# Edge network of a GNN kernel: the derivative projected per edge before the sums, and a boundary fetch moved

## The chip, the cores and the metric

One core of a Trainium2 chip runs the whole program. The metric is the device time of one execution in microseconds. The kernel before took 9272.82 us (median of 3 runs, 9271.57 to 9283.72).

## The reference

Four graph layers run over 6,250 nodes and 106,250 directed edges sorted by destination. The change lies in the third, which is the gradient of an energy with respect to the node features:

```python
def get_H(xx):
    z = xx @ W_fc.T
    e = sigmoid(concat([z[src], z[dst]]) @ W_attn.T)
    w = exp(e - segment_max(e, dst)[dst])
    h = segment_sum(w / segment_sum(w, dst)[dst] * z[src], dst)
    h1 = segment_sum((h @ W_encK.T + b_encK)[src], dst)
    K = mlp3(h1, ...)                                       # tanh, relu, linear
    ue = (h @ W_p1.T + b_p1)[src] + (h @ W_p2.T + b_p2)[dst]
    U = mlp3(ue, ...)                                       # per edge, 64 wide
    return sum(segment_sum(K[src] * U, dst))
dHdx = grad(get_H)(x)
x = x + dHdx @ J.T - dHdx @ D.T
```

Per edge the derivative with respect to `ue` (64 numbers) goes to the source node through W_p1 and to the destination node through W_p2, in both cases down to 32 numbers.

## The kernel before

Edges lie in 128 partitions of 832, in source order for the edge network, which takes them in 26 steps of 32 edges per partition. In a step VectorE spreads the source's rows along its run of edges with scans, adds the destination's rows (fetched by GpSimd, 832 indirect fetches), ScalarE and TensorE go up and down the network, and VectorE forms the derivative, keeps it per edge (64 numbers) and scans it together with the hidden row (128 features) into sums by source. GpSimd then puts each edge's derivative in destination order (832 indirect puts). Behind the 35th group of 16 puts it fetches the ends of the source sums; after the last put 26 steps sum the rows by destination. While GpSimd puts, VectorE weighs pieces of the dense matrix ahead of the gradient's way back. TensorE brings both sums down to 32 numbers per node only after they are complete. Earlier, while GpSimd still sorts the edges with 832 puts, it fetches one boundary term of attention behind the 768th.

Of the kernel before, what the change touches and what calls it, by code (L numbers as in the profile page):

```python
# [78 lines left out]
def build(nc, x_in, src_in, dst_in, src_t_in, w_in, weights_in, vectors_in, out):  # L79
    ctx = ExitStack()  # L80
    with ctx:
# [242 lines left out]
        for n, at in (("hsum", 16000), ("mean", 17664)):  # L324
# [8 lines left out]
        UX, UOUT = region(0, 4096), region(20480, 4096)  # L333
        UXP, UM = ([region(a + b * 4096, 4096) for b in range(2)] for a in (4096, 12288))
        UT, UHB = region(24576, 2048), region(26624, 2048)
        UG2 = [region(a, 2048) for a in (28672, 41188)]
        packB = [region(30720 + b * 512, 512) for b in range(2)]
        UDR = [region(37092 + b * 2048, 2048) for b in range(2)]
        MASKS = [bank[4 + b][:, 0:16 * CJ] for b in range(2)]
        DTURN = [bank[6], bank[7]]  # L340

        HD = region(0, 2 * HALF)
        HFM, COUNT64S = region(19200, HALF), region(22400, HALF)
        DFM1, DFM2, DD = region(16000, HALF), region(12800, HALF), region(37092, HALF)
        GK = region(24000, QUARTER)
        DX = [region(37092 + b * 2048, 2048) for b in range(2)]
        DM, DOUT = [region(41188, 2048), region(34148, 2048)], [region(19200, 2048), region(32100, 2048)]
# [14 lines left out]
                "hx_split", "a_made", "ka_made", "hd_made", "gk_made", "gk_split", "gk_whole", "dh_made", "dd_made", "b_made",  # L362
# [14 lines left out]
        ALIAS_AT, XK_AT, GK_AT, HD_AT = 768, 15, 42, 34  # L377
# [12 lines left out]
        for name, _, _ in PRODUCTS:  # L390
# [1315 lines left out]
        def _(dve):  # L1706
# [332 lines left out]
            begin(dve, carry[:], *MASKS, wide=16)  # L2039
# [12 lines left out]
            for k in range(2 * IT):  # L2052
# [777 lines left out]
```

## Time and profile before

| | |
|---|---|
| median of the timed runs | 9272.82 us |
| profiled execution | 9278.92 us, span 9275.3 us |
| busy PE / DVE / ACT / POOL | 51% / 50% / 30% / 59% |
| POOL puts `xd`, 832 | 832.4 us busy, 1000 ns mean, 256.3 us idle between |
| POOL fetches of the destination's rows, 832 | 946.5 us busy, 1138 ns mean, 1068.1 us idle before |
| DVE scans L646, 494 | 591.4 us busy, 1263 ns mean |

The span is that of the profiled execution. PE is TensorE, DVE VectorE, ACT ScalarE, POOL GpSimd, SP the DMA issuer SyncE. Busy shares are over the whole span; many engines take turns. An arrow `<-` behind an idle time names what ended it.

### The profile page before, as it was taken

To read this page: it belongs to the slowest core of one execution; us is meant where nothing else is said; L and a number is where in the kernel's file an instruction comes from. 1 tells how busy PE (TensorE), PEld (TensorE's weight loads), DVE (VectorE), ACT (ScalarE), POOL (GpSimd) and SP (SyncE) were. 2 spreads that over 40 slices of the span, in tenths; PEclk is the share of its full clock that TensorE was granted. 3 is DMA by queue.
4 is the path that set the end of the run, shared out by engine and by line. 5 is a ranking of instruction groups with operands and counts; after the bars stand their busy time and mean duration, and the time that the engine had idled before them with its cause. 6 is when DMAs were issued, how large, how long until landed. Compare 5 with 4: busy or idle time off the path is not lost.

```text
span 9275.3 us, 76989 instructions
## 1 busy us (share of the span) xinstructions
PE 4767.8 (51%) x27764; PEld 2560.8 (28%) x27764; DVE 4598.6 (50%) x6056; ACT 2825.6 (30%) x2202; POOL 5455.3 (59%) x5420
## 2 busy tenths in 40 slices
PE   1000007999357777765467656344440004618976
PEld 0000006888112222221122222244440003412333
DVE  6789747777100000000398960388885531247760
ACT  0111110000000000000298950266666740247740
POOL 5777777777777777777720017688877777520000
PEclk6555555555578999987698975666665557859986
DMA  9876216444499999999599999455559976949877
GB/s 237 310 284 220 57 49 147 151 151 148 181 415 406 415 407 407 415 407 415 190 281 258 288 204 377 137 205 204 207 197 345 377 278 217 351 162 337 317 260 295
DMA packets 1253055, 2482.87 MB, mean 268 GB/s; under 512 B 567207, under 2 KB 868714, under 8 KB 1221274
## 3 DMA queue, kind: packets, MB, share of 16 engines
q1 hardware_dynamic: 1046906, 2154.99, 65.1%
q0 software_dynamic: 187136, 170.29, 6.9%
q10 hardware_dynamic: 18720, 153.79, 4.3%
q8 instruction: 170, 2.79, 0.1%
q14 instruction: 123, 1.01, 0.0%
HBM read 1645.76 MB, written 750.94 MB: 258 GB/s over the span
## 4 chain that ended last, share of the span: by engine, by line
POOL 55%; issue 18%; PE 8%; ACT 6%; DMA 6%; ACTq 4%; DVE 2%; DVEq 1%; SPq 0%; POOLq 0%
POOL arena L492 18%; POOL xd L495 9%; POOL cells_w L495 9%; POOL cells_c L495 9%; POOL sorted L495 8%; PE ps L1135 5%; DMA arena<-cells_c 4%; ACT arena L1112 3%; ACTq L1111 3%; ACT arena L1110 2%; PE ps L961 1%; ACTq L2359 1%; PE ps L1250 1%; POOL xq L495 1%; POOL xk L495 1%
## 5 line engine op out<-in xcount | busy, mean ns | idle before, releaser
L751 PE MATMUL ps<-arena 128*64 128x458 f32 (+2 forms) x7252 | 1327.8, 645 | 652.7 <-DMA arena<-cells_w 649.6
L492 POOL DMA_INDIRECT arena<-t_a,arena x832 | 946.5, 1138 | 1068.1 <-DMA t_a<-arena 814.9
L1135 PE MATMUL ps<-arena 128*33 128x400 f32 x6336 | 1139.5, 514 | 301.6 <-DVE arena L1130 294.6
L495 POOL DMA_INDIRECT sorted<-arena x832 | 858.7, 1032 | 286.1 <-issue 286.1
L495 POOL DMA_INDIRECT cells_c<-arena x832 | 810.9, 975 | 295.0 <-issue 295.0
L495 POOL DMA_INDIRECT xd<-arena x832 | 832.4, 1000 | 256.3 <-issue 253.2
L495 POOL DMA_INDIRECT cells_w<-arena x832 | 813.4, 978 | 280.8 <-issue 280.8
L492 POOL DMA_INDIRECT arena<-t_kv,idx x832 | 825.9, 993 | 258.7 <-issue 253.2
L778 DVE COPY carry<-ps 64x128 f32<-64x128 f32 (+1 forms) x5 | 1.5, 295 | 1837.4 <-PE ps L751 1837.4
L751 PEld LDWEIGHTS ps<-arena 128*64 128x64 f32 (+1 forms) x7252 | 430.2, 146 | 1531.0 <-issue 866.9
L1135 PEld LDWEIGHTS ps<-arena 128*33 128x33 f32 x6336 | 362.7, 113 | 1076.0 <-issue 635.9
L1648 ACT ACTIVATE norm_cols<-norm_cols 128x1 f32<-128x1 f32 x5 | 1.0, 203 | 2097.8 <-DVE norm_cols L1630 2097.8
L1124 DVE TENSOR_TENSOR arena<-arena 128x1600 f32<-128x1600 f32 x304 | 553.5, 1821 | 163.6 <-DMA arena<-cells_turned 127.8
L1359 PE MATMUL ps<-arena 128*128 128x50 bf16 x832 | 72.5, 220 | 1046.4 <-DVE arena L1347 1046.4
L646 DVE TENSOR_TENSOR_SCAN arena<-ps,arena 128x512 f32<-128x512 f32 (+2 forms) x494 | 591.4, 1263 | 7.6
L1130 DVE SCALAR_TENSOR_TENSOR arena<-arena 128x1600 f32<-128x1600 f32 x304 | 555.0, 1826 | 25.4 <-issue 1.7
L1112 ACT ACTIVATE arena<-arena,half 128x1600 f32<-128x1600 f32 x304 | 495.4, 1630 | 21.8 <-issue 1.1
L1458 PE MATMUL ps<-arena,packT 128*128 128x50 f32 x1664 | 428.2, 408 | 0.0
L1458 PEld LDWEIGHTS ps<-arena,packT 128*128 128x128 f32 x1664 | 427.9, 331 | 0.0
L883 PE MATMUL ps<-ident,arena 128*64 128x128 f32 x300 | 21.8, 318 | 760.9 <-DVEq L209 760.1
L961 PE MATMUL ps<-arena 128*64 128x400 f16 x1568 | 279.0, 506 | 248.0 <-DMA arena<-cells_c 227.8
L1110 ACT ACTIVATE arena<-arena,a_src 128x1600 f32<-128x1600 f32 x196 | 316.3, 1614 | 107.3 <-DVEq L209 51.6
(541 smaller groups left out, 9146.7 us busy)
## 6 DMA issues: line engine op xcount, KB each, us to landing
arena<-cells_w SPq DMA_DIRECT2D x245, 3200.0 KB, 26.1
arena<-cells_c SPq DMA_DIRECT2D x294, 800.0 KB, 5.4
arena<-cells_turned SPq DMA_DIRECT2D x200, 800.0 KB, 8.6
cells_w<-arena SPq DMA_DIRECT2D x49, 3200.0 KB
weighed_cells<-arena SPq DMA_DIRECT2D x92, 1600.0 KB, 14.3
arena<-weighed_cells SPq DMA_DIRECT2D x92, 1600.0 KB, 9.9
cells_c<-arena SPq DMA_DIRECT2D x50, 1600.0 KB
cells_turned<-arena SPq DMA_DIRECT2D x100, 800.0 KB, 5.3
```

Source lines behind the costliest of these rows:

```text
L492: return pool.indirect_dma_start(dst, None, table, bass.IndirectOffsetOnAxis(ap=index, axis=0))
L495: return pool.indirect_dma_start(table, bass.IndirectOffsetOnAxis(ap=index, axis=0), source, None)
L646: dve.tensor_tensor_scan(to[:, piece], mask[:, 0:n * CJ], buf[:, piece], 0.0, ALU.mult, ALU.add)
L751: mm = pe.matmul(bank[base + k][g * f:(g + 1) * f, 0:m], rows_of, tile[:, g * width + at:g * width + at + m], start=first, stop=last, skip ...
L961: mm = pe.matmul(bank[(4 if i == 0 else 0) + c][64 * g:64 * g + 64, 0:400], pieces, moving[:, a:a + 400], start=first, stop=last, skip_gro ...
L1110: act.activation(tanh[b], piece_of(OTHER[name][phase], h), ACT.Tanh, bias=own[:, t:t + 1])
L1111: act.drain()
L1112: last = act.activation(expo[b], tanh[b], ACT.Exp, scale=0.5, bias=half[:])
L1124: last = dve.tensor_tensor(expo[b], expo[b], piece_of(counts_of(name, p), h), ALU.mult)
L1130: dve.scalar_tensor_tensor(tanh[b], tanh[b], -1.0, expo[b], ALU.add, ALU.mult).then_inc(S["weighed"], 1)
L1135: last = pe.matmul(bank[4 * h + c][64 * kind:64 * kind + 33, 0:400], own[:, t, :], moving[:, 400 * c:400 * c + 400], start=t == 0, stop=do ...
L1458: pe.matmul(to[:, 0:NT], packT[k % 2][:, i * P:(i + 1) * P], snap[k % 2][:, i * NT:(i + 1) * NT], start=True, stop=True, skip_group_check= ...
```

## The change

The weights of both projections are laid in one block-diagonal tile `WD`, and TensorE multiplies every edge's derivative with it, so that 32 + 32 numbers per edge remain: one half is summed by source with the 64 hidden features (96 in place of 128), the other is kept, put and summed by destination (32 in place of 64). The spread row's sum is turned before the tanh and stays turned on the way down, which is one matmul of 512 columns per quarter. Source-only copies move between ScalarE and VectorE, the boundary fetch goes from the 768th to the 704th put, the placing of the source rows from the 15th to the 17th group of fetches, and the second gradient pass becomes one addition.

```diff
-        R = {f: dram(f"runs{f}", (EP + 1 + P, f)) for f in (41, 64, 128)}
+        R = {f: dram(f"runs{f}", (EP + 1 + P, f)) for f in (32, 41, 96)}
         XQ, XK = dram("xq", (ER, 32)), dram("xk", (ER, 128))
-        A2E, DE, XD = dram("a2_edges", (EP, 64)), dram("d_edges", (EP, 64)), dram("xd", (EP, 64))
+        A2E, DE, XD = dram("a2_edges", (EP, 64)), dram("d_edges", (EP, 32)), dram("xd", (EP, 32))
...
-        ALIAS_AT, XK_AT, GK_AT, HD_AT = 768, 15, 42, 34
+        ALIAS_AT, XK_AT, GK_AT, HD_AT = 704, 17, 42, 34
...
-        def gradient_pe(pe, source, weight, first):
-
-            if not first:
-                pe.wait_ge(S["fm_taken"], STEP["dhf"])
+        def gradient_pe(pe):
+
             for t in range(NT):
                 to = bank[4 + t // 16][:, t % 16 * 32:t % 16 * 32 + 32]
-                g, at = t // (NT // 2), t % (NT // 2) * P
-                a = slice(64 * g, 64 * g + 64)
-                if t == NT // 2:
-                    last.then_inc(S["group_done"], 1)
-                    groups_done[0] += 1
-                    pe.wait_ge(S["group_done"], groups_done[0])
-                last = pe.matmul(to, source[a, at:at + P], weight[a, :], start=first and t % 16 == 0, stop=not first,
+                pe.matmul(to, SUMS3[0:96, t * P:t * P + P], fold[32][0:96, 0:32], start=t % 16 == 0, stop=False, skip_group_check=True)
+            for k in range(4):
+                n = min(512, QUARTER - 512 * k)
+                last = pe.matmul(bank[4 + k][:, 0:n], ident[:], D_SRC[:, 512 * k:512 * k + n], start=False, stop=True,
                                  skip_group_check=True)
-                if first:
-                    last = pe.matmul(to, SUMS3[0:96, t * P:t * P + P], fold[32][0:96, 0:32], start=False, stop=False,
-                                     skip_group_check=True)
-                elif t % 16 == 15 or t == NT - 1:
-                    last.then_inc(S["fm_made"], 1)
+            last.then_inc(S["fm_made"], 1)
...
+            dve.memset(WD, 0.0)
+            dve.drain()
+            for h in range(2):
+                a = slice(64 * h, 64 * h + 64)
+                for i, weight in enumerate((WD1, WD2)):
+                    dve.tensor_scalar(WD[a, 64 * h + 32 * i:64 * h + 32 * i + 32], weight[a], -1.0, None, ALU.mult)
+            begin(dve, carry[:, 0:FS], *MASKS, wide=16)
 
             def spread_step(k):
 
+                dve.wait_ge(S["prepared"], PREPARED["umlp"] + k + 1)
                 dve.wait_ge(S["umlp_masked"], k + 1)
-                scan(dve, MASKS[k % 2], UXP[k % 2], P, spread_carry, wide=16, goes_on=firsts[k % 2][:])
+                b = k % 2
+                first = by_feature(UXP[b], P)[:, :, 0]
+                dve.scalar_tensor_tensor(first, spread_carry[:, 0:P], firsts[b][:], first, ALU.mult, ALU.add)
                 dve.drain()
-                for u in range(UG):
-                    t = slice(8 * u, 8 * u + 8)
-                    dve.tensor_tensor(rows(UT, 64)[:, t, :], turned(UXP[k % 2], 64, 64)[:, t, :], rows(UG2[k % 2], 64)[:, t, :],
-                                      ALU.add).then_inc(S["umlp_pre"], 1)
+                for at in range(0, 64, 16):
+                    dve.tensor_tensor_scan(GIVEN, MASKS[b], UXP[b][:, (64 + at) * CJ:(80 + at) * CJ], 0.0, ALU.mult, ALU.add)
+                    dve.drain()
+                    dve.tensor_copy(spread_carry[:, 64 + at:80 + at], by_feature(GIVEN, 16)[:, :, CJ - 1])
+                    last = dve.tensor_tensor(rows(UT, 64)[:, :, at:at + 16], turned(GIVEN, 16), rows(UG2[b], 64)[:, :, at:at + 16], ALU.add)
+                    if at == 48:
+                        last.then_inc(S["umlp_spread"], 1)
+                    dve.drain()
+                dve.sem_inc(S[f"free{b}"], 1)
+                for at in range(0, 64, 16):
+                    piece = UXP[b][:, at * CJ:(at + 16) * CJ]
+                    dve.tensor_tensor_scan(piece, MASKS[b], piece, 0.0, ALU.mult, ALU.add)
+                dve.drain()
+                dve.tensor_copy(spread_carry[:, 0:64], by_feature(UXP[b], 64)[:, :, CJ - 1])
+                dve.drain()
+
+            def gate(k, u):
+
+                t = slice(8 * u, 8 * u + 8)
+                dve.wait_ge(S["umlp_relu"], UG * k + u + 1)
+                dve.scalar_tensor_tensor(rows(UHB, 64)[:, t, :], psO[u % 2].rearrange("p (j f) -> p j f", f=64), 0.0,
+                                         turned(UXP[k % 2], 64)[:, t, :], ALU.is_gt, ALU.mult).then_inc(S["umlp_gated"], 1)
+
+            def carry_in(k, f, at):
+
+                first = by_feature(UM[k % 2], f, at)[:, :, 0]
+                dve.scalar_tensor_tensor(first, carry[:, at:at + f], firsts[k % 2][:], first, ALU.mult, ALU.add)
+                dve.drain()
+
+            def sum_features(k, at):
+
+                piece = UM[k % 2][:, at * CJ:(at + 16) * CJ]
+                return dve.tensor_tensor_scan(piece, MASKS[k % 2], piece, 0.0, ALU.mult, ALU.add)
 
             spread_step(0)
+            for u in range(UG):
+                gate(0, u)
             for k in range(2 * IT):
                 b = k % 2
-                slope, hb, dr = rows(UG2[b], 64), rows(UHB, 64), rows(UDR[b], 64)
-                dve.wait_ge(S["umlp_tanh"], UG * (k + 1))
-                dve.scalar_tensor_tensor(slope, rows(UT, 64), -1.0, rows(UT, 64), ALU.mult, ALU.mult)
-                for u in range(UG):
-                    t = slice(8 * u, 8 * u + 8)
-                    dve.wait_ge(S["umlp_relu"], UG * k + u + 1)
-                    dve.scalar_tensor_tensor(hb[:, t, :], turned(UM[b], 64)[:, t, :], 0.0, turned(UXP[b], 64)[:, t, :], ALU.is_gt,
-                                             ALU.mult).then_inc(S["umlp_slope"], 1)
-                dve.drain()
-                if k + 1 < 2 * IT:
+                more = k + 1 < 2 * IT
+                if more:
                     spread_step(k + 1)
+                carry_in(k, 64, 0)
                 for u in range(UG):
                     t = slice(8 * u, 8 * u + 8)
                     dve.wait_ge(S["umlp_down"], UG * k + u + 1)
+                    dve.scalar_tensor_tensor(packT[u % 2][:], TANH_T[b][:, 512 * u:512 * u + 512], -1.0, DOWN, ALU.add,
+                                             ALU.mult).then_inc(S["umlp_taken"], 1)
+                    sum_features(k, 16 * u)
+                    dve.wait_ge(S["umlp_given"], UG * k + u + 1)
                     if u == 0:
                         dve.wait_ge(S[f"d_kept{b}"], CREDIT + 16 * (k // 2))
-                    last = dve.scalar_tensor_tensor(dr[:, t, :], slope[:, t, :], 1.0, DTURN[u % 2].rearrange("p (j f) -> p j f", f=64),
-                                                    ALU.add, ALU.mult)
-                    last.then_inc(S["umlp_taken"], 1)
+                    got = GIVEN.rearrange("p (j f) -> p j f", f=64)
+                    dve.tensor_copy(turned(UM[b], 32, 64)[:, t, :], got[:, :, 0:32])
+                    dve.tensor_copy(rows(UDR[b], 32)[:, t, :], got[:, :, 32:64]).then_inc(S["d_made"], 1)
                 dve.drain()
-                dve.sem_inc(S[f"free{b}"], 1)
-                dve.tensor_copy(turned(UM[b], 64, 64), dr)
+                if more:
+                    gate(k + 1, 0)
+                    gate(k + 1, 1)
+                carry_in(k, 32, 64)
+                for at in (64, 80):
+                    sum_features(k, at)
                 dve.drain()
-                scan(dve, MASKS[b], UM[b], P, carry, wide=16, goes_on=firsts[b][:]).then_inc(S["scanned"], 1)
+                dve.tensor_copy(carry[:, 0:FS], by_feature(UM[b], FS)[:, :, CJ - 1]).then_inc(S["scanned"], 1)
                 dve.drain()
+                if more:
+                    gate(k + 1, 2)
+                    gate(k + 1, 3)
             join_rows_dve(dve, OS)
             carried_dve(dve, "umlp")
             ahead_dve(dve)
-            ends_dve(dve, "umlp", P, bank[7][:, P:2 * P])
+            ends_dve(dve, "umlp", FS, bank[7][:, P:2 * P])
...
+            def turned_dve(k):
 
                 dve.wait_ge(S[f"loaded{k % 2}"], LOADED["dsum"] + LOADS["dsum"] * (k // 2 + 1))
                 if k >= 2:
                     dve.wait_ge(S["dsum_out"], k - 1)
-                dve.tensor_copy(by_feature(DM[k % 2], 32), rows(DX[k % 2], 64).rearrange("p j f -> p f j")[:, 0:32, :])
-
-            half_turned(0)
+                dve.tensor_copy(by_feature(DM[k % 2], 32), rows(DX[k % 2], 32).rearrange("p j f -> p f j"))
+                dve.drain()
+                dve.sem_inc(S[f"free{k % 2}"], 1)
+
+            turned_dve(0)
             for k in range(2 * IT):
                 b = k % 2
                 dve.wait_ge(S["prepared"], PREPARED["dsum"] + k + 1)
-                dve.drain()
-                dve.sem_inc(S[f"free{b}"], 1)
-                scan(dve, DMASK[b], DM[b], 64, carry, goes_on=firsts[b][:]).then_inc(S["scanned"], 1)
+                scan(dve, DMASK[b], DM[b], 32, carry, goes_on=firsts[b][:]).then_inc(S["scanned"], 1)
                 if k + 1 < 2 * IT:
-                    half_turned(k + 1)
+                    turned_dve(k + 1)
                 dve.drain()
             carried_dve(dve, "dsum")
-            ends_dve(dve, "dsum", 64, bank[3])
+            ends_dve(dve, "dsum", 32, bank[3])
             await_ends(dve, "dsum")
-            ready(dve, "dd_made")
-            for k in range(7):
-                dve.wait_ge(S["fm_made"], STEP["DD"] + k + 1)
-                to, got = by_feature_of(DFM2, k, 4)
-                dve.tensor_copy(to, got).then_inc(S["fm_taken"], 1)
             dhf = nodes(DHF, 32)
-            for made, t, got in node_banks("dhf", 32, bank[4:8]):
-                dve.wait_ge(S["fm_made"], made)
-                dve.tensor_copy(dhf[:, t, :], got).then_inc(S["fm_taken"], 1)
+            dve.wait_ge(S["fm_made"], STEP["dhf"] + 1)
+            for k in range(4):
+                t = slice(16 * k, min(16 * k + 16, NT))
+                got = bank[4 + k][:, 0:(t.stop - t.start) * 32].rearrange("p (t f) -> p t f", f=32)
+                last = dve.tensor_tensor(dhf[:, t, :], nodes(D_DST, 32)[:, t, :], got, ALU.add)
+            last.then_inc(S["fm_taken"], 1)
...
+            def tanh_act(k, u):
+                act.wait_ge(S["umlp_turned"], 2 * UG * k + u + 1)
+                if k >= 2:
+                    act.wait_ge(S["umlp_taken"], UG * (k - 2) + u + 1)
+                act.activation(TANH_T[k % 2][:, 512 * u:512 * u + 512], psT[u % 2], ACT.Tanh).then_inc(S["umlp_turned_copied"], 1)
+
+            def relu_act(k, u):
+                act.wait_ge(S["umlp_up"], UG * k + u + 1)
+                act.activation(turned(UM[k % 2], 64)[:, 8 * u:8 * u + 8, :],
+                               psO[u % 2].rearrange("p (j f) -> p j f", f=64), ACT.Relu).then_inc(S["umlp_relu"], 1)
+
+            def square_act(k, u):
+                piece = TANH_T[k % 2][:, 512 * u:512 * u + 512]
+                act.activation(piece, piece, ACT.Square)
+
             def up_act(k):
+                tanh_act(k, 0)
+                tanh_act(k, 1)
+                relu_act(k, 0)
+                tanh_act(k, 2)
+                square_act(k, 0)
+                relu_act(k, 1)
+                tanh_act(k, 3)
+                square_act(k, 1)
+                relu_act(k, 2)
+                relu_act(k, 3)
+
+            def packed_act(k):
                 for u in range(UG):
-                    act.wait_ge(S["umlp_pre"], UG * k + u + 1)
-                    piece = UT[:, 512 * u:512 * (u + 1)]
-                    act.activation(piece, piece, ACT.Tanh).then_inc(S["umlp_tanh"], 1)
-                for u in range(UG):
-                    act.wait_ge(S["umlp_turned"], 2 * UG * k + u + 1)
-                    act.copy(packT[u % 2][:], psT[u % 2]).then_inc(S["umlp_turned_copied"], 1)
-                    act.wait_ge(S["umlp_up"], UG * k + u + 1)
-                    act.activation(turned(UM[k % 2], 64)[:, 8 * u:8 * u + 8, :],
-                                   psO[u % 2].rearrange("p (j f) -> p j f", f=64), ACT.Relu).then_inc(S["umlp_relu"], 1)
+                    act.wait_ge(S["umlp_turned"], 2 * UG * k + UG + u + 1)
+                    if k >= 1:
+                        act.wait_ge(S["umlp_down"], UG * (k - 1) + u + 1)
+                    act.copy(packB[u], psT[u % 2]).then_inc(S["umlp_turned_copied"], 1)
 
             def sums_act(k):
                 b = k % 2
                 act.wait_ge(S["scanned"], SCANNED["umlp"] + k + 2)
                 act.wait_ge(S[f"stored{1 - b}"], STORED["umlp"] + 16 * ((k + 1) // 2))
-                act.copy(rows(UOUT, P), turned(UM[b], P))
+                act.copy(rows(UOUT, FS), turned(UM[b], FS))
                 act.drain()
-                act.dma_start(by_edge(R[P])[:, step(k), :], rows(UOUT, P)).then_inc(S[f"stored{b}"], 16)
+                act.dma_start(by_edge(R[FS])[:, step(k), :], rows(UOUT, FS)).then_inc(S[f"stored{b}"], 16)
 
             source_act(0)
             mask_act(0)
+            mask_act(1)
             source_act(1)
             up_act(0)
+            square_act(0, 2)
+            square_act(0, 3)
+            act.drain()
             for k in range(2 * IT):
                 b = k % 2
-                if k + 1 < 2 * IT:
-                    mask_act(k + 1)
-                for u in range(UG):
-                    act.wait_ge(S["umlp_turned"], 2 * UG * k + UG + u + 1)
-                    act.copy(packB[u % 2], psT[u % 2]).then_inc(S["umlp_turned_copied"], 1)
+                packed_act(k)
                 if k >= 1:
                     sums_act(k - 1)
+                if k + 2 < 2 * IT:
+                    source_act(k + 2)
                 if k + 1 < 2 * IT:
                     up_act(k + 1)
-                act.wait_ge(S["umlp_taken"], UG * (k + 1))
-                act.dma_start(by_edge(DE)[:, step(k), :], rows(UDR[b], 64)).then_inc(S[f"d_kept{b}"], 16)
                 if k + 2 < 2 * IT:
-                    source_act(k + 2)
+                    mask_act(k + 2)
+                if k + 1 < 2 * IT:
+                    square_act(k + 1, 2)
+                    square_act(k + 1, 3)
...
-            def turn(n, source, u):
-
+            def up_turn_pe(k, u):
+
+                n = 2 * UG * k + u
+                pe.wait_ge(S["umlp_spread"], k + 1)
                 if n >= 2:
                     pe.wait_ge(S["umlp_turned_copied"], n - 1)
                 for i in range(4):
-                    last = pe.transpose(psT[u % 2][:, i * P:(i + 1) * P], source[:, (4 * u + i) * P:(4 * u + i + 1) * P], ident[:])
+                    last = pe.transpose(psT[u % 2][:, i * P:(i + 1) * P], UT[:, (4 * u + i) * P:(4 * u + i + 1) * P], ident[:])
                 last.then_inc(S["umlp_turned"], 1)
 
-            def up_pe(k):
-                n = 2 * UG * k
-                for u in range(UG + 1):
-                    if u < UG:
-                        pe.wait_ge(S["umlp_tanh"], UG * k + u + 1)
-                        turn(n + u, UT, u)
-                    if u == 0:
-                        continue
-                    v = u - 1
-                    if UG * k + v >= 2:
-                        pe.wait_ge(S["umlp_relu"], UG * k + v - 1)
-                    pe.matmul(psO[v % 2].rearrange("p (j f) -> p j f", f=64), ones_bf[:],
-                              bias_parts[:].unsqueeze(1).broadcast_to([P, 8, 64]),
-                              start=True, stop=False, skip_group_check=True)
-                    pe.wait_ge(S["umlp_turned_copied"], n + v + 1)
-                    for i in range(4):
-                        last = pe.matmul(psO[v % 2][:, i * P:(i + 1) * P], packT[v % 2][:, i * P:(i + 1) * P],
-                                         weights[:, up:up + P], start=False, stop=True, skip_group_check=True)
-                    last.then_inc(S["umlp_up"], 1)
-
-            def down_pe(k):
-                n = 2 * UG * k + UG
-                for u in range(UG + 1):
-                    if u < UG:
-                        pe.wait_ge(S["umlp_slope"], UG * k + u + 1)
-                        turn(n + u, UHB, u)
-                    if u == 0:
-                        continue
-                    v = u - 1
-                    if UG * k + v >= 2:
-                        pe.wait_ge(S["umlp_taken"], UG * k + v - 1)
-                    pe.wait_ge(S["umlp_turned_copied"], n + v + 1)
-                    for i in range(4):
-                        last = pe.matmul(DTURN[v % 2][:, i * P:(i + 1) * P], packB[v % 2][:, i * P:(i + 1) * P],
-                                         weights[:, down:down + P], start=True, stop=True)
-                    last.then_inc(S["umlp_down"], 1)
-
-            up_pe(0)
+            def up_pe(k, u):
+
+                if UG * k + u >= 2:
+                    pe.wait_ge(S["umlp_gated"], UG * k + u - 1)
+                pe.matmul(psO[u % 2].rearrange("p (j f) -> p j f", f=64), ones_bf[:],
+                          bias_parts[:].unsqueeze(1).broadcast_to([P, 8, 64]),
+                          start=True, stop=False, skip_group_check=True)
+                pe.wait_ge(S["umlp_turned_copied"], 2 * UG * k + u + 1)
+                for i in range(4):
+                    at = 512 * u + i * P
+                    last = pe.matmul(psO[u % 2][:, i * P:(i + 1) * P], TANH_T[k % 2][:, at:at + P], weights[:, up:up + P],
+                                     start=False, stop=True, skip_group_check=True)
+                last.then_inc(S["umlp_up"], 1)
+
+            def down_turn_pe(k, u):
+
+                n = 2 * UG * k + UG + u
+                pe.wait_ge(S["umlp_gated"], UG * k + u + 1)
+                pe.wait_ge(S["umlp_turned_copied"], n - 1)
+                for i in range(4):
+                    last = pe.transpose(psT[u % 2][:, i * P:(i + 1) * P], UHB[:, (4 * u + i) * P:(4 * u + i + 1) * P], ident[:])
+                last.then_inc(S["umlp_turned"], 1)
+
+            def down_pe(k, u):
+
+                pe.wait_ge(S["umlp_taken"], UG * k + u)
+                pe.wait_ge(S["umlp_turned_copied"], 2 * UG * k + UG + u + 1)
+                pe.matmul(DOWN, weights[:, down:down + P], packB[u], start=True, stop=True).then_inc(S["umlp_down"], 1)
+
+            def give_pe(k, u):
+
+                pe.wait_ge(S["umlp_taken"], UG * k + u + 1)
+                pe.wait_ge(S["d_made"], UG * k + u)
+                for i in range(4):
+                    last = pe.matmul(GIVEN[:, i * P:(i + 1) * P], packT[u % 2][:, i * P:(i + 1) * P], WD, start=True, stop=True)
+                last.then_inc(S["umlp_given"], 1)
+
+            up_turn_pe(0, 0)
+            up_turn_pe(0, 1)
+            up_pe(0, 0)
+            up_turn_pe(0, 2)
+            up_pe(0, 1)
+            up_turn_pe(0, 3)
+            up_pe(0, 2)
+            up_pe(0, 3)
             for k in range(2 * IT):
-                down_pe(k)
-                if k + 1 < 2 * IT:
-                    up_pe(k + 1)
-            ends_pe(pe, "umlp", OS, P, bank[7][:, P:2 * P])
+                more = k + 1 < 2 * IT
+                for u in range(UG):
+                    down_turn_pe(k, u)
+                down_pe(k, 0)
+                if more:
+                    up_turn_pe(k + 1, 0)
+                    up_turn_pe(k + 1, 1)
+                give_pe(k, 0)
+                down_pe(k, 1)
+                give_pe(k, 1)
+                down_pe(k, 2)
+                if more:
+                    up_pe(k + 1, 0)
+                    up_turn_pe(k + 1, 2)
+                give_pe(k, 2)
+                down_pe(k, 3)
+                if more:
+                    up_pe(k + 1, 1)
+                    up_turn_pe(k + 1, 3)
+                give_pe(k, 3)
+                if more:
+                    up_pe(k + 1, 2)
+                    up_pe(k + 1, 3)
+            ends_pe(pe, "umlp", OS, FS, bank[7][:, P:2 * P])
...
-            gradient_pe(pe, DFM1, WD1, True)
-            ends_pe(pe, "dsum", OD, 64, bank[3])
-            await_made(pe, "dd_made")
-            to_features_pe(pe, "DD", nodes(DD, 64), 4)
-            gradient_pe(pe, DFM2, WD2, False)
+            gradient_pe(pe)
+            ends_pe(pe, "dsum", OD, 32, bank[3])
...
+            others("a_src", OTHER["back"], (0,))
+            sp.wait_ge(S["fm_made"], STEP["dhf"] + 1)
+            back_sp(sp, range(2, 3))
             await_made(sp, "b_made")
             sp.dma_start(by_node(TB["b33"]), nodes(B33, 33)).then_inc(S["tables_kept"], 16)
-            others("a_src", OTHER["back"])
```

## Rows read from the trace of the kernel before

**Rows 1.** Timeline: start, us, engine, line, operation, count, idle before and its releaser.

```profile
4512.72 0.30 SPq L2722 DMA_DIRECT2D row_a_dst<-last_row  x1
...
4580.56 0.28 DVE L1967 TENSOR_SCALAR joined<-ident,a_dst 128x128 f32<-128x128 f32 x1 [67.91 <-DMA a_dst<-row_a_dst,alias_i]
...
6048.32 2.29 DVE L2056 SCALAR_TENSOR_TENSOR arena<-arena 128x2048 f32<-128x2048 f32 x1
...
6087.11 2.29 DVE L2056 SCALAR_TENSOR_TENSOR arena<-arena 128x2048 f32<-128x2048 f32 x1
```

**Rows 2.** Groups by line, DVE, 5500 to 8000 us: busy, mean ns, idle before.

```profile
L672 DVE TENSOR_TENSOR joined<-joined,ps 128x128 f32<-128x128 f32 x1 | 0.3, 288 | 36.6 <-DMA joined<-runs,join_s 36.6
```

**Rows 3.** Chain that ended last, 8046 to 8367 us: start, us, what.

```profile
8046.37 4.93 DMA arena<-xd
...
8235.80 3.85 DMA runs<-arena
...
8344.78 22.22 DMA arena<-row_a_src
```

More of the change, by code:

```diff
@@ L332, in build @@
         SPILLED = region(25600, 6500)
[L333 to L338, printed above, removed]
+        FS = 96
+        UX, UOUT = region(0, 4096), region(18432, FS * CJ)
+        UXP = [region(4096 + b * 4096, 4096) for b in range(2)]
+        UM = [region(12288 + b * FS * CJ, FS * CJ) for b in range(2)]
+        TANH_T = [region(21504 + b * 2048, 2048) for b in range(2)]
+        UHB = region(25600, 2048)
+        UG2 = [region(a, 2048) for a in (27648, 39140)]
+        packB = [region(29696 + u * 512, 512) for u in range(4)]
+        WD = region(31744, P)
+        UT = region(41188, 2048)
+        UDR = [region(37092 + b * 1024, 1024) for b in range(2)]
         MASKS = [bank[4 + b][:, 0:16 * CJ] for b in range(2)]
-        DTURN = [bank[6], bank[7]]
-        HD = region(0, 2 * HALF)
+        DOWN, GIVEN = bank[6], bank[7]
+        HD = region(0, NT * FS)
         HFM, COUNT64S = region(19200, HALF), region(22400, HALF)
-        DFM1, DFM2, DD = region(16000, HALF), region(12800, HALF), region(37092, HALF)
+        D_SRC, D_DST = region(39140, QUARTER), region(37092, QUARTER)
         GK = region(24000, QUARTER)
-        DX = [region(37092 + b * 2048, 2048) for b in range(2)]
-        DM, DOUT = [region(41188, 2048), region(34148, 2048)], [region(19200, 2048), region(32100, 2048)]
+        DX = [region(37092 + b * 1024, 1024) for b in range(2)]
+        DM, DOUT = [region(41188, 1024), region(34148, 1024)], [region(33124, 1024), region(32100, 1024)]
         DMASK = [ps[:, b * 1024:b * 1024 + 32 * CJ] for b in range(2)]
@@ L2081, in _ @@
             ahead_dve(dve)
-            ends_dve(dve, "umlp", P, bank[7][:, P:2 * P])
+            ends_dve(dve, "umlp", FS, bank[7][:, P:2 * P])
             await_ends(dve, "umlp")
             ready(dve, "hd_made")
-            for name, fm in (("H", HFM), ("D", DFM1)):
-                for k in range(7):
-                    dve.wait_ge(S["fm_made"], STEP[name] + k + 1)
-                    to, got = by_feature_of(fm, k, 7)
-                    dve.tensor_copy(to, got).then_inc(S["fm_taken"], 1)
+            for k in range(7):
+                dve.wait_ge(S["fm_made"], STEP["H"] + k + 1)
+                to, got = by_feature_of(HFM, k, 7)
+                dve.tensor_copy(to, got).then_inc(S["fm_taken"], 1)
             dve.wait_ge(S["rows_read"], 16 * 12)
@@ L2342, in rows_act @@
                 act.wait_ge(S[f"free{b}"], FREE["dsum"] + k // 2 + 1)
-                act.dma_start(rows(DX[b], 64), by_edge(XD)[:, step(k), :]).then_inc(S[f"loaded{b}"], 16)
+                act.dma_start(rows(DX[b], 32), by_edge(XD)[:, step(k), :]).then_inc(S[f"loaded{b}"], 16)
             def before_scan_act(k):
@@ L2349, in before_scan_act @@
                          OD.same[:, k * CJ + 1:(k + 1) * CJ].unsqueeze(1).broadcast_to([P, 32, CJ - 1]))
-                act.copy(firsts[b][:], OD.same[:, k * CJ:k * CJ + 1])
-                act.wait_ge(S[f"loaded{b}"], LOADED["dsum"] + LOADS["dsum"] * (k // 2 + 1))
-                act.copy(by_feature(DM[b], 32, 32), rows(DX[b], 64).rearrange("p j f -> p f j")[:, 32:64, :]).then_inc(S["prepared"], 1)
+                act.copy(firsts[b][:], OD.same[:, k * CJ:k * CJ + 1]).then_inc(S["prepared"], 1)
             def after_scan_act(k):
@@ L2357, in after_scan_act @@
                 act.wait_ge(S[f"stored{b}"], STORED["dsum"] + 16 * (k // 2))
-                act.copy(rows(DOUT[b], 64), turned(DM[b], 64)).then_inc(S["dsum_out"], 1)
+                act.copy(rows(DOUT[b], 32), turned(DM[b], 32)).then_inc(S["dsum_out"], 1)
                 act.drain()
-                act.dma_start(by_edge(R[64])[:, step(k), :], rows(DOUT[b], 64)).then_inc(S[f"stored{b}"], 16)
+                act.dma_start(by_edge(R[32])[:, step(k), :], rows(DOUT[b], 32)).then_inc(S[f"stored{b}"], 16)
             for b in range(STAGES):
@@ L2611, in load @@
                 pool.wait_ge(S[f"d_kept{c // 2 % 2}"], CREDIT + 16 * (c // 4 + 1))
-                pool.dma_start(staged(c % STAGES), edges16(DE, c)).then_inc(S[f"to_give{c % STAGES}"], 16)
+                pool.dma_start(rows(GS[c % STAGES], 32, 16), edges16(DE, c)).then_inc(S[f"to_give{c % STAGES}"], 16)
             load(0)
@@ L2725, in _, with others @@
             sp.wait_ge(S["filled"], 16 * (FILLS + 52))
-            def others(row, to):
-                for phase in range(2):
+            def others(row, to, phases=(0, 1)):
+                for phase in phases:
                     sp.dma_start(to[phase], ROW[row][phase * HALF:(phase + 1) * HALF, :].rearrange("n o -> o n").broadcast_to([P, HALF])).then_inc(S[f"other{phase}"], 16)
```

29 lines of the change are left out of this document (14 added, 15 removed), and 4 rows, old and new, of the table STEPS.

## Prediction

> In the stretch that the change rewrites, three workers run side by side: GpSimd issues 832 row fetches and then 832 row puts, VectorE works through the 26 steps of the edge network and then the weighing ahead, and the two meet at the sums' ends, where the kernel needs the later of them. Today VectorE is there first and waits 36.6 us for GpSimd [rows 2]. Behind that meeting everything runs in series.
>
> First, the boundary term. VectorE sits idle 67.9 us until the fetch behind the 768th put lands, although its row went out at 4512.7 [rows 1]. Behind the 704th put the fetch waits only for the row, so attention starts about 63 us earlier, and with it the edge network.
>
> Second, the edge network. A step lasts 38.8 us on VectorE [rows 1]. The change drops two of sixteen scans, the copy of 2048 elements and the slope pass, but adds eight reads of the projected product and makes each quarter wait for TensorE twice, on the way down and for the projection. I estimate 40 to 41 us for a step, 40 us more over 26 steps. GpSimd is relieved (its placement of the source rows no longer comes too early) and ceases to be the later one. The meeting comes earlier by 36.6 + 63 - 40, about 60 us [rows 2]. The puts behind it are as many as before and cost the same each.
>
> Third, the sum of the put rows. It lasts 189 us, from 8046.4 to 8235.8, or 7.3 us a step [rows 3]. Half the features leave about 5 us: 55 us less. Fourth, its tail: turning the sums into features, one copy per bank and the second gradient pass go, some 25 us by estimate, and the 22 us for the source row moves ahead [rows 3]: about 45 us.
>
> Sum: 60 + 55 + 45 = 160 us, 9113 us.
>
> The strongest way to the other side: the doubled waits on TensorE stretch a step from 38.8 to 47 us; then 26 steps cost 213 us and nearly everything is lost, 9285 us.
>
> I predict 9113 us, 8 times in 10 between 9030 and 9190; faster 0.94, within 0.2% 0.03, slower 0.03.

## The result and the profile after

The changed kernel took 9005.7 us (median of 4 runs, 8999.37 to 9014.55) where the kernel before took 9278.27 us in the same runs: a ratio of 0.9704, 95% interval 0.9689 to 0.9718, faster by some 270 us. The forecast of 9113 us, with a range down to 9030, had the direction and not the size.

| | before | after | earlier by |
|---|---|---|---|
| profiled execution, span | 9275.3 | 8998.2 | 277.1 |
| table of the destination's rows is kept, first fetch | 5515.8 | 5464.3 | 51.5 |
| edge network starts (first load of source rows) | 5927.1 | 5880.6 | 46.5 |
| weighing ahead starts (ScalarE's first tanh) | 6996.4 | 6902.5 | 93.9 |
| weighing ahead, VectorE's last product starts | 7574.0 | 7438.6 | 135.4 |
| GpSimd arrives at the sums' ends | 7609.8 | 7346.2 | 263.6 |
| the ends begin (put of the joined row) | 7613.0 | 7450.4 | 162.6 |
| last put of an edge's derivative | 8041.4 | 7880.0 | 161.4 |
| sum by destination, last store | 8235.8 | 7994.3 | 241.5 |
| gradient's way back, TensorE's first product of 3200 | 8344.4 | 8075.3 | 269.1 |
| its 81st product | 8390.3 | 8109.0 | 281.3 |
| its last product | 8950.1 | 8669.2 | 280.9 |
| last layer's first product | 9012.3 | 8732.5 | 279.8 |

The timeline around the boundary fetch of the kernel after, DVE, POOL and SP's queue, which answers to the first two rows of [rows 1]: start, us, operation, idle before.

```profile
4507.27 0.30 SPq L2811 DMA_DIRECT2D row_a_dst<-last_row  x1
...
4508.91 0.98 POOL L497 DMA_INDIRECT a_dst<-row_a_dst,alias_i  x1 [14.28 <-DMA row_a_dst<-last_row]
...
4515.85 0.45 DVE L1963 TENSOR_SCALAR joined<-ident,a_dst 128x128 f32<-128x128 f32 x1 [8.64 <-DMA a_dst<-row_a_dst,alias_i]
```

VectorE's wait fell from 67.9 to 8.6 us, and now GpSimd waits 14.3 us for the row. The stage behind it did not keep all of that: its table is there 51.5 us earlier.

One step of the edge network on DVE in the kernel after (timeline; the rest of the step is scans, small copies and more of the same). It answers to the step rows of [rows 1].

```profile
6108.72 1.96 DVE L2071 SCALAR_TENSOR_TENSOR arena<-ps,arena 128x512 f32<-128x512 f32 x2
...
6117.50 0.68 DVE L2055 TENSOR_TENSOR arena<-ps,arena 128x512 f32<-128x512 f32 x1
...
6133.03 0.60 DVE L2104 COPY arena<-ps 128x256 f32<-128x256 f32 x1 [1.03 <-PE ps L2572]
6133.47 0.40 DVE L2105 COPY arena<-ps 128x256 f32<-128x256 f32 x1
6134.73 0.69 DVE L2097 SCALAR_TENSOR_TENSOR packT<-arena,ps 128x512 f32<-128x512 f32 x1 [0.86 <-PE ps L2565]
...
6146.18 1.96 DVE L2071 SCALAR_TENSOR_TENSOR arena<-ps,arena 128x512 f32<-128x512 f32 x2
```

From 6108.72 to 6146.18 a step is 37.5 us, where the one shown of the kernel before was 38.8. That pair understates the change: over the whole edge network the mean step fell from 39.4 to 37.2 us. The two waits for TensorE in a quarter are 1 us each, not more.

At the sums' ends the tile `joined` on POOL, which answers to [rows 2], shows the roles exchanged (timeline of POOL, kernel after):

```profile
7346.16 1.00 POOL L497 DMA_INDIRECT joined<-runs,join_s  x1 [0.31 <-issue]
7450.42 0.98 POOL L500 DMA_INDIRECT runs<-joined,join_s  x1 [103.26 <-DVEq L678]
```

GpSimd is there 103 us too early, where VectorE had waited 36.6 us for it.

Ahead of the sums' ends VectorE weighs pieces of the dense matrix ahead. Its second operation on a piece, 92 times, before and after (duration in ns, first and last start in us):

```profile
L1209 DVE SCALAR_TENSOR_TENSOR arena<-ps,arena x92: 1823/1825/1826, 7007.1 to 7574.0; 128x1600 f32<-128x1600 f32 x92
```

```profile
L1205 DVE SCALAR_TENSOR_TENSOR arena<-ps,arena x92: 1823/1825/1826, 6910.6 to 7438.6; 128x1600 f32<-128x1600 f32 x92
```

From first to last it is 566.9 us before and 528.0 after; this stretch is called the weighing below.

The chain that ended last, kernel after, which answers to [rows 3]:

```profile
7882.52 3.57 DMA arena<-xd
...
7924.58 2.29 DVE arena L651
7927.05 1.07 DVE arena L2173
7928.63 2.29 DVE arena L651
...
7994.30 2.61 DMA runs<-arena
...
8063.86 3.42 DMA arena<-runs,end_d
8069.41 1.83 DVE arena L2201
...
8075.65 10.05 SPq L2818
8085.79 14.07 DMA arena<-cells_turned
```

The sum by destination lasts 111.8 us (7882.5 to 7994.3) in place of 189.4. Its step is 4.0 us and VectorE sets it. Before, ScalarE set it with 7.0 us: in the kernel before, its copies of a step were these (timeline, ACT):

```profile
8099.10 1.93 ACT L2352 COPY arena<-arena 128x1024 f32<-128x1024 f32 x1
8100.93 3.69 ACT L2358 COPY arena<-arena 128x2048 f32<-128x2048 f32 x1
```

The first of the two went to VectorE, and the second is 128x1024 and 1.97 us now.

Behind the sum, the same product of the way back has to be compared in both kernels. TensorE's timelines, before and after:

```profile
8344.41 7.52 PE L1135 MATMUL ps<-arena 128*33 128x400 f32 x32 [6.23 <-DVEq L209]
8376.91 11.02 PE L1135 MATMUL ps<-arena 128*33 128x400 f32 x48 [24.98 <-DVE arena L1130]
8390.31 4.90 PE L1135 MATMUL ps<-arena 128*33 128x400 f32 x28 [2.39 <-DVE arena L1130]
```

```profile
8075.27 7.05 PE L1131 MATMUL ps<-arena 128*33 128x400 f32 x32 [77.65 <-DVEq L209]
8083.45 2.88 PE L1131 MATMUL ps<-arena 128*33 128x400 f32 x16 [1.12 <-DVE arena L1126]
8087.11 2.88 PE L1131 MATMUL ps<-arena 128*33 128x400 f32 x16 [0.78 <-DVE arena L1126]
8103.67 6.57 PE L1131 MATMUL ps<-arena 128*33 128x400 f32 x22 [13.68 <-DVE arena L1126]
```

The 81st product starts at 8390.3 us before and at 8109.0 us after, and from there on both kernels take the same time to the last one (559.8 and 560.2 us).

### The profile page after: what moved, and what is told of

Read it like the earlier page. It is cut to its first block, busy times and chain, and to the rows that moved or that the text cites. A ratio compares the mean times of both kernels' runs of the same rounds, so it can differ in the third digit from the quotient of the medians.

```text
span 8998.2 us, 77283 instructions
## 1 busy us (share of the span) xinstructions
PE 4832.1 (54%) x27580; PEld 2528.6 (28%) x27580; DVE 4433.3 (49%) x6256; ACT 2687.3 (30%) x2176; POOL 5309.9 (59%) x5420
## 4 chain that ended last, share of the span: by engine, by line
DMA 32%; POOL 24%; PE 17%; DVE 9%; issue 9%; ACT 4%; DVEq 3%; ACTq 2%; SPq 1%; POOLq 0%
DMA arena<-cells_w 15%; POOL arena L497 11%; POOL cells_w L500 9%; DMA arena<-cells_c 9%; PE ps L756 5%; PE ps L1131 4%; DMA weighed_cells<-arena 4%; POOL xd L500 3%; PE ps L2572 2%; ACT arena L1108 2%; ACTq L1107 2%; DVE ps L2052 1%; PE ps L2565 1%; DMA arena<-hot 1%; ACT arena L1106 1%
## 5 line engine op out<-in xcount | busy, mean ns | idle before, releaser
L497 POOL DMA_INDIRECT arena<-t_a,arena x832 | 788.5, 948 | 970.0 <-DMA t_a<-arena 716.9
L1131 PE MATMUL ps<-arena 128*33 128x400 f32 x6336 | 1161.9, 522 | 351.9 <-DVE arena L1126 272.9
L500 POOL DMA_INDIRECT sorted<-arena x832 | 883.4, 1062 | 292.9 <-issue 292.9
L1355 PEld LDWEIGHTS ps<-arena 128*128 128x128 bf16 x832 | 44.7, 115 | 1075.4 <-DVE arena L1343 1075.4
L1110 ACT ACTIVATE arena<-arena 128x1600 f32<-128x1600 f32 x228 | 346.7, 1520 | 0.0
```

What stands on the lines that cost most here:

```text
L497: return pool.indirect_dma_start(dst, None, table, bass.IndirectOffsetOnAxis(ap=index, axis=0))
L500: return pool.indirect_dma_start(table, bass.IndirectOffsetOnAxis(ap=index, axis=0), source, None)
L1110: last = act.activation(tanh[b], tanh[b], ACT.Square)
L1131: last = pe.matmul(bank[4 * h + c][64 * kind:64 * kind + 33, 0:400], own[:, t, :], moving[:, 400 * c:400 * c + 400], start=t == 0, stop=do ...
```

## Why GpSimd came so much earlier: two timelines of the kernel before

GpSimd's fetches of the destination's rows had a mean of 1138 ns and have 948 now, 158 us over 832 fetches, though they are the same fetches. In the kernel before some of them last 2 to 4 us. POOL and DVE of one stretch (timeline, kernel before):

```profile
6049.17 2.26 POOL L492 DMA_INDIRECT arena<-t_a,arena  x1 [0.30 <-issue]
6051.73 4.19 POOL L492 DMA_INDIRECT arena<-t_a,arena  x1 [0.30 <-issue]
...
6066.22 1.29 POOL L492 DMA_INDIRECT arena<-t_a,arena  x1 [0.30 <-issue]
...
6074.69 2.28 POOL L492 DMA_INDIRECT arena<-t_a,arena  x1 [0.30 <-issue]
```

```profile
6050.53 4.57 DVE L2060 SCALAR_TENSOR_TENSOR arena<-arena 128x512 f32<-128x512 f32 x4
...
6065.70 3.85 DVE L2048 TENSOR_TENSOR arena<-arena 128x512 f32<-128x512 f32 x4
...
6074.86 1.99 DVE L2075 COPY arena<-arena 128x2048 f32<-128x2048 f32 x1
```

The fetch at 6049.17 stands beside the slope pass of VectorE (6048.32, 2.29 us), the one at 6051.73 beside the four gates, the one at 6074.69 beside the copy. Each ends with the operation beside it or shortly after. Beside the plain additions from 6065.70 on a fetch takes 1.29 us at most; over all 26 steps it is up to 1.69 us there, against 0.94 us for a fetch with nothing beside it. The change drops the slope pass and the copy, and its gates and additions read PSUM. Whether the place of an operand is enough to explain a held fetch is tried below, with the gates' operand back in SBUF.

## Experiments

The theory: the ends of the sums by source are a meeting of GpSimd and VectorE, the later one sets it, and what lies behind it runs in series. The rivals: GpSimd alone sets it (its fetches became 158 us shorter, nearly the 162.6 us of the meeting), or VectorE alone.

**The two placements alone.**

```diff
 (kernel before)
-        ALIAS_AT, XK_AT, GK_AT, HD_AT = 768, 15, 42, 34
+        ALIAS_AT, XK_AT, GK_AT, HD_AT = 704, 17, 42, 34
```

> The kernel before with the two placements of the change alone: the boundary fetch behind the 704th put instead of the 768th, and the placing of the source rows behind the 17th group of fetches instead of the 15th. Theory (the sums' ends are a meeting of two workers, and the later one sets it): VectorE starts the edge network 46 us earlier, GpSimd gets 51 us from the boundary fetch and 36 us from the wait that the later placing removes. VectorE would be ready for the meeting at 7575.8 - 46 = 7530 us, GpSimd at 7609.8 - 87 = 7523 us, so the meeting comes 80 us earlier and the time falls by about 80 us, to a ratio of 0.991. Rival (only the earlier start of attention counts, the placing is worth nothing): 46 to 51 us, ratio 0.995.

Measured: 9217.77 us, ratio 0.9918 (0.9902 to 0.9935). The tile `joined` on POOL (duration in ns, first and last start in us), the two sides of the meeting:

```profile
L492 POOL DMA_INDIRECT joined<-runs,join_s x1: 1001/1001/1001, 7531.2 to 7531.2; - x1
L495 POOL DMA_INDIRECT runs<-joined,join_s x1: 977/977/977, 7548.4 to 7548.4; - x1
```

GpSimd arrives at 7531.2 us and now has to wait for VectorE, until 7548. The rival's 0.995 lies outside the interval. GpSimd's 78.6 us are therefore not all of value: 64.6 us of them reach the meeting, where 80 had been expected.

**The rewrite alone.**

```diff
 (kernel after)
-        ALIAS_AT, XK_AT, GK_AT, HD_AT = 704, 17, 42, 34
+        ALIAS_AT, XK_AT, GK_AT, HD_AT = 768, 15, 42, 34
```

> The kernel after with the two placements put back (768th put, 15th group), so that the rewritten edge network and the narrow sums stand alone. Theory (VectorE is the later worker after the change): it is ready 47 us earlier by shorter steps and some 40 us by a shorter weighing ahead, less 9 us of a wait that shows at its end, at about 7497 us; GpSimd is there at about 7450 us. The meeting comes some 113 us earlier than 7610 us, the narrow sum and its tail give 78 + 45 us and the way back loses 12 us: 224 us less than the kernel before, a ratio of 0.976, 50 us over the kernel after. Rival (GpSimd sets the meeting throughout, and its 160 us of shorter fetches are the gain): the meeting comes 160 us earlier and the ratio is 0.971, no more than 10 us over the kernel after.

Measured: 9052.09 us, ratio 0.9746 (0.973 to 0.9763). GpSimd is there at 7424.6 us, waits 69.4 us, and the ends begin at 7495.0. That GpSimd sets the meeting throughout falls: 0.971 is outside. The parts alone save 0.8% and 2.5%, together 3.0%. In the profiles the ends begin 64.6 and 118.0 us earlier, and 162.6 us with both: the 36.6 us that VectorE had waited for GpSimd can be taken away only once.

**Wide puts.**

```diff
 (kernel after)
-... XD = ... dram("xd", (EP, 32))
+... XD = ... dram("xd", (EP, 64))
-                        GS[c % STAGES][:, j * 32:(j + 1) * 32]).then_inc(...)
+                        GS[c % STAGES][:, j * 32:j * 32 + 64]).then_inc(...)
-                act.dma_start(rows(DX[b], 32), by_edge(XD)[:, step(k), :])
+                act.dma_start(rows(DX[b], 32), by_edge(XD)[:, step(k), 0:32])
```

> The kernel after, with every put of a derivative writing 64 numbers (256 bytes) instead of 32; the numbers behind the first 32 are those of the neighbour edge and are not read, and the loads of the following sum read the first half of each row. Theory (the weighing ahead is bound by a saturated DMA, and the narrow puts left it more of the bandwidth): the weighing ahead goes back from 528 us to about 567 us, the meeting comes about 39 us later, and the end with it; the sum by destination may become longer too, since its loads are then pieces of 128 bytes, and that is read from its own stretch and set aside. Rival (the width of the puts is nothing to the weighing, which became shorter for another reason): it stays at 528 us and the meeting where it is.

Measured: 9034.72 us, ratio 0.973 (0.9714 to 0.9747). The weighing ahead took 536.0 us (6909.5 to 7445.5), 8 us more than in the kernel after and not 39; the rest of the loss lies in the sum by destination, 129.2 us in place of 111.8, whose loads are pieces of 128 bytes. The expectation was wrong in size: the puts are only one of GpSimd's two streams, and with them it moved 16.0 MB where the kernel before had 27.3. The run does not separate the theories: with narrow transfers alone the weighing took 528.0 to 537.6 us in four runs.

**The gates' operand back in SBUF.**

```diff
 (kernel after)
-                dve.scalar_tensor_tensor(rows(UHB, 64)[:, t, :], psO[u % 2].rearrange("p (j f) -> p j f", f=64), 0.0,
+                dve.scalar_tensor_tensor(rows(UHB, 64)[:, t, :], turned(UM[k % 2], 64)[:, t, :], 0.0,
                                          turned(UXP[k % 2], 64)[:, t, :], ALU.is_gt, ALU.mult)
```

> The kernel after, with one operand moved: the four gates of a step read the hidden row from its SBUF copy, as in the kernel before, and not from PSUM. Theory of the stalls (a scalar-tensor-tensor of VectorE with both tensors in SBUF holds up a GpSimd fetch while it runs; with one in PSUM it does not): each pair of gates holds one fetch for about 2 us, some 3 to 4 us in each step of 37.5 us, and the mean of the 832 fetches rises from 948 ns to 1010 to 1050 ns, 50 to 80 us in all. Theory of the meeting (GpSimd now arrives 103 us before VectorE): none of that reaches the end; the time rises only by what the gates themselves take more, 0.1 us each, 10 us in all, ratio to the kernel before 0.971 to 0.973. Rivals: the fetches had become faster for another reason, and their mean stays at 948 ns; or GpSimd sets the meeting, and the time rises by the 50 to 80 us.

Measured: 9013.12 us, ratio 0.9703 (0.9686 to 0.9719), as the kernel after. The group of POOL's fetches in this run:

```profile
L497 POOL DMA_INDIRECT arena<-t_a,arena x832 | 840.1, 1010 | 976.6 <-DMA t_a<-arena 723.2 <-issue 253.3
```

and its timeline, POOL and DVE, over one step:

```profile
6121.60 2.53 POOL L497 DMA_INDIRECT arena<-t_a,arena  x1 [0.31 <-issue]
6126.93 2.39 POOL L497 DMA_INDIRECT arena<-t_a,arena  x1 [0.31 <-issue]
```

```profile
6121.07 2.21 DVE L2071 SCALAR_TENSOR_TENSOR arena<-arena 128x512 f32<-128x512 f32 x2
6126.31 2.19 DVE L2071 SCALAR_TENSOR_TENSOR arena<-arena 128x512 f32<-128x512 f32 x2
```

One operand moved from PSUM to SBUF brings back held fetches, here one of 2.4 to 2.5 us beside each pair of gates, and 52 us over the 832 fetches (840.1 in place of 788.5), a third of the 158. The slope pass, the copy and the additions were not put back: for them the coincidence in the timelines is all there is. GpSimd arrives at 7427.8 us, 82 us later than in the kernel after (12 us of that because its first fetch started later in this run), and the time does not move: its slack had been 103 us. It still waits 41.5 us for VectorE. The ends begin at 7470.3 us in this profile, 20 us later, 13 of them by the later start and 7 because the weighing took 534.9 us.

**Wide loads and puts.**

```diff
 (wide puts, and)
-                pool.dma_start(rows(GS[c % STAGES], 32, 16), edges16(DE, c))
+                pool.dma_start(staged(c % STAGES), edges16(A2E, c))
-                        GS[c % STAGES][:, j * 32:j * 32 + 64]).then_inc(...)
+                        GS[c % STAGES][:, j * 64:(j + 1) * 64]).then_inc(...)
```

> The kernel after, with both transfers of GpSimd in the stretch of the puts at their old width: each load brings 512 KB instead of 256 KB and each put writes 256 bytes instead of 128. The loads read the table of the destination's rows, which is 64 wide, so the derivative is left out of what is put and summed. Theory (what GpSimd moves is taken from a saturated DMA, and the weighing ahead pays for it): with the width of the puts alone restored GpSimd moved 16.0 MB in that stretch in place of 11.0, and the weighing took 536.0 us in place of 528.0; at the old widths it moves 21 to 24 MB and the weighing takes 548 to 560 us (566.9 us with 27.3 MB in the kernel before). The meeting comes 20 to 32 us later than in the kernel after, and the sum by destination is about 20 us longer, as it was with the wide puts alone, since its loads are pieces of 128 bytes: 40 to 52 us over the kernel after. Rival (the weighing became shorter for another reason than the bytes, and the 8 us were scatter): 528 to 538 us.

This kernel puts and sums rows of the destination's table and leaves the derivative out, so its result is not the gradient and only its times are read.

Measured: 9045.59 us, ratio 0.976 (0.9744 to 0.9776). The weighing took 546.5 us (6905.4 to 7451.9), just under the expected 548 and clear of the rival's 538. DMA queues over the weighing, packets, MB and share of the 16 engines, kernel after (6912 to 7430 us):

```profile
DMA packets 127032, 191.22 MB, mean 369 GB/s; under 512 B 7774, under 2 KB 125663, under 8 KB 127023
q1 hardware_dynamic: 114675, 180.13, 98.9%
q0 software_dynamic: 12348, 11.02, 6.7%
```

and of this run (6915 to 7440 us):

```profile
DMA packets 125667, 197.76 MB, mean 377 GB/s; under 512 B 7582, under 2 KB 117898, under 8 KB 125658
q1 hardware_dynamic: 112378, 176.51, 93.9%
q0 software_dynamic: 13280, 21.17, 11.3%
```

q0 is GpSimd's queue. Its bytes come out of a rate that stays at 369 to 377 GB/s, and 375 in the kernel before. Bytes are not all of it, though. In windows just inside the weighing (for the two runs with wide transfers a few us wider than those above):

| GpSimd's transfers | puts in the window | its MB | weighing, us |
|---|---|---|---|
| narrow (kernel after) | 331 | 11.0 | 528.0 |
| narrow, placements put back | 361 | 12.0 | 532.9 |
| narrow, gates from SBUF | 382 | 12.6 | 534.9 |
| narrow, GpSimd delayed (next run) | 403 | 13.1 | 537.6 |
| puts wide | 328 | 16.3 | 536.0 |
| loads and puts wide | 328 | 21.8 | 546.5 |
| wide (kernel before) | 420 | 27.3 | 566.9 |
| wide, placements moved | 419 | 27.3 | 569.1 |

At the same number of puts the width costs 18.5 us. At the same width the weighing is longer the more puts fall into it, that is, the later GpSimd is done. No run changed only that number.

**GpSimd delayed.**

```diff
 (kernel after, in the loop of the fetches)
+                if c >= XK_AT:
+                    for _ in range(7):
+                        pool.iota(region(43494, 506).bitcast(I32), [[1, 506]], base=0, channel_multiplier=0)
+                        pool.drain()
```

> The kernel after, with seven small index fills of a free region on GpSimd behind each of the last 35 groups of fetches; nothing else is changed. They take by estimate 4 to 5 us for a group, 140 to 175 us in all, as much as the stalls of the kernel before. Theory of the meeting (GpSimd arrives 103 us before VectorE in the kernel after, and the later one sets the sums' ends): the first 103 us cost nothing, the rest all, so GpSimd arrives at 7485 to 7520 us, VectorE waits for it again, and the time rises by 35 to 70 us over the kernel after. Rival A (VectorE's chain alone set the end in both kernels, and GpSimd's relief is worth nothing): the time stays within 10 us. Rival B (GpSimd sets the end throughout): the time rises by the full 140 to 175 us.

Measured: 9174.54 us, ratio 0.9901 (0.9884 to 0.9917). The delay was larger than estimated, since each fill of 0.55 us has a gap beside it:

```profile
L2692 POOL IOTA arena<- 128x506 int32 x245 | 135.3, 552 | 115.2 <-issue 92.6
```

The tile `joined` on POOL in this run:

```profile
L497 POOL DMA_INDIRECT joined<-runs,join_s x1: 997/997/997, 7611.2 to 7611.2; - x1
L500 POOL DMA_INDIRECT runs<-joined,join_s x1: 972/972/972, 7614.3 to 7614.3; - x1
```

GpSimd arrives at 7611.2 us, 265 us later than in the kernel after. VectorE, itself held some 72 us by late fetches, still has to wait 89.8 us for it. The ends begin at 7614.3 us, 163.9 us later: 265 less the slack of 103 is 162. Both rivals fall, the one of no loss and the one of the full delay; the second by the measured delay of 265 us alone, as the loss of 164 us lies in the 140 to 175 us that it had been given beforehand. The times expected for GpSimd's arrival and for the loss (7485 to 7520, 35 to 70 us) missed with the size of the delay, the rule that joins them held.

## Why the prediction was wrong in size

The main cause of the measured 270 us: the ends of the sums by source, for which VectorE and GpSimd must both be done, begin 162.6 us earlier (7450.4 in place of 7613.0 us). Both workers had to become faster for that. Delaying GpSimd in the changed kernel to 7611.2 us, where the kernel before had it, left a gain of 1.0% (9174.5 us) out of 3.0%. Moving the boundary fetch and the placing of the source rows alone, with VectorE's work as before, let the ends begin at 7548.4 us, with GpSimd waiting for VectorE, and gained 0.8%. The other parts of the gain are the narrow sum by destination, 77.6 us, and the way from it to the gradient's way back, 39.8 us.

Two steps of the prediction failed above all: the edge network's step was forecast longer and became shorter, and the weighing ahead was left at its length without a reason.

- *The boundary fetch saves VectorE about 63 us.* VectorE's wait fell by 59 us, from 67.9 to 8.6, and its next operation starts 64.7 us earlier, but the stage behind it passed on 51.5, and the edge network started 46.5 us earlier. An overestimate of 16 us; why the stages between kept 18 us is open.
- *A step of the edge network grows from 38.8 to 40 or 41 us.* This step failed. The mean step fell from 39.4 to 37.2 us, and the whole network became 47 us shorter and not 40 longer, a miss of 87 us. The waits for TensorE and the eight new reads were seen. In one step of each trace VectorE's idle time before results of TensorE grew from 2.6 to 5.3 us, and the eight reads took 4.0 us. What was given too little weight is what goes: the slope pass of 2.29 us, the copy of 1.99, two scans of 1.1 to 1.2 each, and the four additions, which fell from 1.02 to 0.68 us each.
- *The weighing ahead keeps its length.* It was not named, and the sum took it as unchanged. This step failed too. It fell from 566.9 to 528.0 us, 39 us. The DMA engines are 90% busy or more all through it, and GpSimd's traffic in it fell from 27.3 to 11.0 MB. With GpSimd's loads and puts made wide again, 21.2 MB, and as many puts in the stage, the weighing took 546.5 us, so 18.5 of the 39 us are the width. The other 20 are not separated by a run. They go with the number of puts that fall into the stage, 420 before and 331 after, since GpSimd is done earlier: with narrow transfers and 361, 382 and 403 puts it took 532.9, 534.9 and 537.6 us.
- *GpSimd ceases to be the later one.* Right, and needed. It comes 263.6 us earlier: 51.5 from the fetch behind the 704th put, 36 from the placing of the source rows, 158 from fetches that VectorE no longer holds up, and 18 in the puts. The prediction saw only that the placing relieves it. Had the stalls stayed, it would have arrived at about 7531 us, as it does in the kernel before with the two placements alone, and by estimate some 80 of the 162.6 us would be missing.
- *The meeting comes about 60 us earlier.* It came 162.6 us earlier: 36.6 of VectorE's old wait, 46.5 of start, 47.4 of steps, 38.9 of weighing and 2.6 between the two make 172.0, less 9.4 us, since VectorE, which no longer waits for GpSimd, waits for its own last store.
- *The sum by destination loses 55 us.* The mechanism was right, the size small: 77.6 us. From 7.3 to 5 us in a step 26 steps give 60 us and not 55, and the step became 4.0 us and not 5, because ScalarE had set it with 7.0 us and gave one copy of 1.93 us away as well as half of another.
- *The tail loses 45 us.* Nearly right: 39.8 us. From the last store of the sum to the first product of the way back it is 108.6 us before and 81.0 after, 27.6 less, for which 25 were estimated; from there to the 81st product it is 45.9 and 33.8 us, where the source row's 22 us had been counted in full. The way back behind it is as long as before (559.8 and 560.2 us from the 81st to the last product).
- *The other side, steps of 47 us.* Nothing of it is seen: no step is longer than 37.9 us.

Together: 162.6 at the meeting, 77.6 in the sum and 39.8 in the tail are 280.0; the puts took 1.2 us more and the pause behind them 2.5 less, which makes 281.3, and some 4 us are lost from there to the end, which leaves the 277.1 of the two spans.

The stalls, by one run: with one operand of the gates moved from PSUM to SBUF the 832 fetches took 840.1 us in place of 788.5, and the time, 9013.1 us, stayed. That is 52 of the 158 us; for the rest, beside the slope pass, the copy and the additions, the evidence is that the long fetches lie beside them in the trace before. The Trainium skill, in SBUF — State Buffer, section Who interferes with whom, says that VectorE and GpSimd share a pair of SBUF ports which is locked for a whole instruction, and that a tensor copy can take it while a tensor-tensor takes only its read side, the latter by inference. The trace before agrees for the copy: beside one of 1.99 us a fetch took 2.28 us. Beside the additions a fetch was held less, but held: up to 1.69 us, against 0.94 us alone. For the scalar-tensor-tensor the run on the gates is the evidence, and with both inputs in SBUF it holds the fetch like the copy.

## What to carry to other kernels

Where two engines meet, write down the arrival of each and its slack, and price a change for both: a gain counts up to the other's arrival, a delay counts from there on (265 us of delay cost 164 with 103 of slack). Narrower data beside a busy DMA is worth time to whoever shares the DMA, even if the engine that moves it is not late (here 18.5 us for 10 MB). Where GpSimd issues indirect transfers and is the later one, let VectorE's two-tensor operations read one input from PSUM; where it has slack, as here after the change, this gains nothing: with the gates reading SBUF the kernel took the same time.

## What was not expected of the hardware

- A GpSimd put takes 0.97 us with 0.3 us to the next, whether its row is 256 bytes or 128 (median 969 ns before, 970 ns after). Halving the row bought nothing on GpSimd itself.
- A scalar-tensor-tensor of 512 elements with both inputs in SBUF holds an indirect fetch of GpSimd (2.4 to 2.5 us beside a pair of gates, 4.19 us beside four); with one input in PSUM it holds none (0.94 us).
- An addition of 512 elements took 1.02 us with both inputs in SBUF and 0.68 us after the change, with one in PSUM; the order in which it walks through its inputs changed too, so which of the two did it is not shown. In the gates, where the run moved the operand alone, the median is 1.15 us from SBUF and 1.02 us from PSUM.
